# A windowed-attention block with a small per-channel MLP: the MLP's tokens laid on both halves of the partitions, without a fold matmul

**Profile.** One profiled execution on the slowest core, in us unless ns is written; L12 is line 12 of the kernel. 1 busy time (PEld: TensorE's weight loads), 2 busy tenths in 40 slices (PEclk: granted clock), 3 DMA queues, 4 the chain that ended last, 5 costly groups with the idle time before them and its releaser, 6 DMA issues.

```text
span 3653.6 us, 130939 instructions
## 1 busy us (share of the span) xinstructions
PE 3587.0 (98%) x44191; PEld 2311.5 (63%) x44191; DVE 2384.9 (65%) x7844; ACT 2373.1 (65%) x6846; POOL 1586.5 (43%) x4168
## 2 busy tenths in 40 slices
PE   8999999999999999999999999999999999999997
PEld 6666666666566666666666666666666666666664
DVE  4676666666666666666666766766766666666664
ACT  2666667667666666666666666666666676676663
POOL 3444444444444444444434444444434444444443
PEclk9999999999999999999999999999999999999998
DMA  4212222112222122122122121222121221221220
GB/s 169 64 57 73 64 65 73 60 62 73 65 64 72 54 69 79 54 69 72 53 75 66 54 73 61 69 73 64 57 79 60 63 73 58 71 73 57 64 72 33
DMA packets 222246, 247.24 MB, mean 68 GB/s; under 512 B 50945, under 2 KB 149249, under 8 KB 221522
## 3 DMA queue, kind: packets, MB, share of 16 engines
q1 hardware_dynamic: 221522, 238.22, 20.9%
HBM read 168.20 MB, written 35.82 MB: 56 GB/s over the span
## 4 chain that ended last, share of the span: by engine, by line
PE 95%; issue 2%; POOL 1%; DVE 1%; ACT 1%; DMA 0%; POOLq 0%; DVEq 0%; ACTq 0%; SPq 0%
PE d_bank L999 25%; PE pt_bank L1088 13%; PE d_bank L1007 13%; PE d_bank L1003 11%; PE s_bank L1031 10%; PE pv_bank L1113 10%; PE d_bank L1017 3%; PE d_bank L1010 3%; PE pv_bank L1116 3%; PE d_bank L992 2%; PE d_bank L1014 1%; PE pt_bank L1095 1%; PE s_bank L967 1%; POOL x L553 0%; DVE s_bank L810 0%
## 5 line engine op out<-in xcount | busy, mean ns | idle before, releaser
L681 ACT ACTIVATE pts<-pt_bank 128x512 f32<-128x512 f32 (+1 forms) x1024 | 596.7, 583 | 1062.5 <-PE pt_bank L1088 1061.2
L999 PE MATMUL d_bank<-ht,wqkv 128*128 128x256 f32 x4160 | 1096.0, 385 | 1.3 <-issue 1.3
L613 ACT ACTIVATE probs<-probs,negm 128x272 f32<-128x272 f32 (+1 forms) x2052 | 1037.2, 507 | 58.4 <-DVE negm L828 58.2
L544 POOL TENSOR_SCALAR_AFFINE_SELECT pts<-pts 128x256 f32<-128x256 f32 x896 | 377.4, 421 | 1571.5 <-ACT pts L681 1570.2
L999 PEld LDWEIGHTS d_bank<-ht,wqkv 128*128 128x128 f32 x4160 | 720.9, 190 | 240.2 <-issue 182.1
L828 DVE CUSTOM_DVE_ANT_0 probs<-s_bank,mask_none 128x272 f32<-128x272 f32 x1664 | 634.7, 437 | 56.9
L810 DVE COPY_PREDICATED s_bank<-beyond,s_bank 128x512 f32<-128x512 int8 x448 | 310.5, 693 | 544.5 <-PE s_bank L1031 542.9
L1088 PE MATMUL pt_bank<-ident,probs 128*128 128x128 f32 x3968 | 619.6, 277 | 31.1 <-issue 20.3
L1088 PEld LDWEIGHTS pt_bank<-ident,probs 128*128 128x128 f32 x3968 | 467.1, 141 | 268.9 <-issue 182.8
L546 POOL TENSOR_SCALAR_AFFINE_SELECT pts<-pts 128x256 f32<-128x256 f32 x1024 | 466.5, 456 | 258.7 <-ACT pts L681 257.6
L1007 PE MATMUL d_bank<-wo,ot 128*128 128x512 f32 x1040 | 525.2, 608 | 1.2 <-DVE tmp L853 1.2
(11 more groups left out here) (105 smaller groups left out, 3680.9 us busy)
## 6 DMA issues: line engine op xcount, KB each, us to landing
xin<-in_x SPq DMA_DIRECT2D x66, 512.0 KB, 4.9
x<-in_x SPq DMA_DIRECT2D x66, 512.0 KB, 3.7
out<-x SPq DMA_DIRECT2D x66, 512.0 KB, 2.8
xt<-in_x_t SPq DMA_DIRECT2D x64, 512.0 KB, 3.6
kw<-kw SPq DMA_DIRECT2D x64, 512.0 KB, 3.7
rts<-scr_r SPq DMA_DIRECT2D x1024, 32.0 KB, 1.9
scr_r<-rinvt SPq DMA_DIRECT2D x1024, 1.0 KB
spread<-scr_s SPq DMA_DIRECT2D x64, 256.0 KB, 3.2
```

What stands on the lines that cost most here:

```text
L544: pool.affine_select(out=pair[:, :, FAR, :], in_=pair[:, :, DIAG, :], compare_op=ALU.is_ge, fill=0.0, base=-1, pattern=[[0, 2], [-1, P]], ...
L613: act.activation(probs[:, h, lo:KEPT], probs[:, h, lo:KEPT], ACT.Exp, scale=-1.0, bias=negm[:, tile, h:h + 1], accum_out=sums[:, tile, h:h ...
L681: act.activation(pts[:, h:h + 2, lo:3, :], pt_bank[:, :].rearrange("p (a b n) -> p a b n", a=2, b=2)[:, :, lo - 1:2, :], ACT.Copy).then_in ...
L999: return pe.matmul(bk[:, gi * CH:(gi + 1) * CH], wqkv[:, k, col:col + P], ht[:, par, k, :], start=k == 0, stop=k == KD - 1)
```

**Starting point.**

- profiled execution, its own time: 3655.4 us
- its span: 3653.6 us
- TensorE matmul busy: 3587.0 us (98%)
- VectorE / ScalarE / GpSimd busy: 2384.9 us (65%) / 2373.1 us (65%) / 1586.5 us (43%)
- TensorE's granted clock, mean: 0.992
- chain that ended last: PE 95%, issue 2%, POOL, DVE and ACT 1% each
- TensorE's waits for a named engine or unexplained, longest in total: 20.3 us "issue" in 7 waits, 10.8 us for ScalarE's copy of the prefix transposes in 8

**Computes.**

```
h = layernorm(x) * (1 + ca) + sa
x = x + ga * attention(h)                  # out projection 512 -> 512
h = layernorm(x) * (1 + cb) + sb
s = h @ Win + bin                          # 512 -> 64
r = relu(s[..., None] * W1 + b1)           # 64 channels x 16 inner units
g = sum(r * W2, over the 16) + b2          # 64
x = x + gb * (g @ Wout + bout)             # 64 -> 512, gb: one row per batch
```

**Change tried.** The 128 partitions now hold the 64 channels of tile 0 above those of tile 1, with 128 tokens in the free direction, so that nothing is folded. The up projection is, for each of 4 slices of the contraction, two matmuls, each with 64 weight columns, that write the upper and the lower half of the partitions. Each of the 16 inner units is one ScalarE and one VectorE instruction over 128 columns (8 of each over 256 before), on slots 3 to 16 and 5 to 18 (3 to 8 and 4 to 9 before). The down projection of a tile takes all 128 rows, with weights that are zero in the other tile's half. bout is multiplied by the gate once per batch and added to the residual by GpSimd, one instruction per step in slot 11; b2 goes into the first accumulation. The order of the dense matmuls and their banks changes with it: the down projections stand among the QK2 and V2 matmuls.

```diff
-DENSE = [("OP0", 2, 86), ("UP", 4, 43), ("OP0", 2, 86), ("QK0", 8, 43), ("QK1", 8, 43), ("OP1", 2, 86), ("G", 1, 53),
-         ("OP1", 2, 86), ("V1", 2, 86), ("DN0", 1, 86), ("V1", 2, 86), ("QK2", 2, 43), ("DN1", 1, 86), ("QK2", 6, 43),
-         ("V2", 4, 86), ("QK3", 2, 43), ("T2a", 1, 44),
+DENSE = [("OP0", 2, 86), ("UP", 4, 25), ("OP0", 2, 86), ("QK0", 8, 43), ("QK1", 8, 43), ("OP1", 4, 86), ("V1", 4, 86), ("QK2", 5, 43), ("DN0", 1, 86), ("QK2", 3, 43),
+         ("V2", 1, 86), ("DN1", 1, 86), ("V2", 3, 86), ("QK3", 2, 43), ("T2a", 1, 44),
...
-BANKS = (("OP0", "QK1", "G", "V1", "DN1", "V2", "T2a", "T2b"), ("UP", "QK0", "OP1", "DN0", "QK2", "QK3"))
+BANKS = (("OP0", "QK1", "V1", "DN0", "V2", "T2a", "T2b"), ("UP", "QK0", "OP1", "QK2", "DN1", "QK3"))
...
-RELU_AT = [3, 3, 4, 5, 5, 6, 7, 8]
-ACC_AT = [4, 4, 5, 6, 6, 8, 8, 9]
+RELU_AT = [3, 3, 4, 5, 6, 7, 9, 11, 11, 12, 12, 13, 14, 15, 15, 16]
+ACC_AT = [5, 5, 6, 6, 8, 9, 10, 13, 13, 13, 14, 14, 17, 17, 18, 18]
...
-                     (9, "LN1"), (12, "Y"), *((z, f"Z{j}") for j, z in enumerate((18, 18, 24, 24))),
+                     (9, "LN1"), (12, "Y"), *((z, f"Z{j}") for j, z in enumerate((18, 21, 24, 24))),
...
-POOL_SLOTS = at_slots(*((8 * q + 6, f"K{q}") for q in range(QUADS)), *((END[x] + 1, x) for x in SUMS),
+POOL_SLOTS = at_slots((8, "GB"), (11, "BIAS"), *((8 * q + 6, f"K{q}") for q in range(QUADS)), *((END[x] + 1, x) for x in SUMS),
...
+            def bias(s):
...
+                pool.tensor_tensor(x2[:, s.k, :, :], x2[:, s.k, :, :], gbb[:, bass.ds(par, 1), :].to_broadcast([P, 2, D]),
+                                   ALU.add).then_inc(biased, 1)
...
-                    act.activation(relu[:, j % 4, :], st[:, :], ACT.Relu, bias=b1c[:, j:j + 1],
+                    act.activation(relu[:, j % 8, :], st[:, :], ACT.Relu, bias=b1c[:, j:j + 1],
...
-                    ins = dve.tensor_scalar(acc[:, :], relu[:, 0, :], w2c[:, 0:1], None, ALU.mult)
+                    ins = dve.tensor_scalar(acc[:, :], relu[:, 0, :], w2c[:, 0:1], b2c, ALU.mult, ALU.add)
...
-                elif name == "G":
-                    bk = s.item(name)[0]
-                    dve.wait_ge(*s.ready(name))
-                    dve.tensor_scalar(gt[0:M, :], d_bank[bk][0:M, 0:CH], b2c, None, ALU.add).then_inc(dense_free[bk], 1)
...
             def ffn_up(bk, k):
-                return pe.matmul(bk[:, 0:CH], win2[:, k, :], h2t[:, k, :], start=k == 0, stop=k == KD - 1)
-
-            def ffn_hidden(s, bk):
-                pe.wait_ge(acc_done, s.n(NJ, NJ))
-                return pe.matmul(bk[0:M, 0:CH], fold[:, :], acc[:, :], start=True, stop=True)
+                for t in range(2):
+                    rows = slice(t * M, (t + 1) * M)
+                    ins = pe.matmul(bk[rows, 0:P], win2[:, k, rows], h2t[:, k, t * P:(t + 1) * P],
+                                    start=k == 0, stop=k == KD - 1, skip_group_check=True)
+                return ins
 
             def ffn_down(bk, t):
-                return pe.matmul(bk[:, :], gt[0:M + 1, t * P:(t + 1) * P], wout65[:, :], start=True, stop=True)
+                return pe.matmul(bk[:, :], acc[:, :], wout2[:, t, :], start=True, stop=True)
...
                     elif name == "DN0":
-                        pe.wait_ge(*s.taken("G"))
+                        pe.wait_ge(acc_done, s.n(NJ, NJ))
```

More of the change, by code:

```diff
@@ L83 @@
 ACT_SLOTS = at_slots(*((END[x], x) for x in ORDER if x[0] in "TQV"),
-                     *((RELU_AT[j], f"U{j}") for j in range(8)), *((25 + 2 * h, f"M{h}") for h in range(2)))
+                     *((RELU_AT[j], f"U{j}") for j in range(16)), *((25 + 2 * h, f"M{h}") for h in range(2)))
 DVE_SLOTS = at_slots(*((8 * q + 6, f"I{q}") for q in range(QUADS)), *((8 * q + 4, f"N{q}") for q in range(QUADS)),
-                     *((ACC_AT[j], f"A{j}") for j in range(8)),
-                     *((aside(END[x]), x) for x in ("OP0", "G", "DN0", "OP1", "DN1", "UP")),
-                     (9, "LN1"), (12, "Y"), *((z, f"Z{j}") for j, z in enumerate((18, 18, 24, 24))),
+                     *((ACC_AT[j], f"A{j}") for j in range(16)),
+                     *((aside(END[x]), x) for x in ("OP0", "DN0", "OP1", "DN1", "UP")),
+                     (9, "LN1"), (12, "Y"), *((z, f"Z{j}") for j, z in enumerate((18, 21, 24, 24))),
                      (aside(END["OP1"] + 2), "LN2"), (aside(END["OP1"] + 5), "X2"))
-POOL_SLOTS = at_slots(*((8 * q + 6, f"K{q}") for q in range(QUADS)), *((END[x] + 1, x) for x in SUMS),
+POOL_SLOTS = at_slots((8, "GB"), (11, "BIAS"), *((8 * q + 6, f"K{q}") for q in range(QUADS)), *((END[x] + 1, x) for x in SUMS),
                       (10, "LN1"), (END["OP1"] + 3, "LN2"))
@@ L115, in attention_block @@
     M = win.shape[1]
-    NJ = w1.shape[1] // 2
-    assert 2 * M == P and WINDOW == CH and CB == 8 and DH == 32 and NJ == 8
+    NJ = w1.shape[1]
+    assert 2 * M == P and WINDOW == CH and CB == 8 and DH == 32 and NJ == 16
     x_rows = x.rearrange("b s d -> (b s) d")
@@ L131, in attention_block @@
         win2 = sb("win2", [P, KD, P])
-        fold = sb("fold", [P, M])
-        wout65 = sb("wout65", [M + 1, D])
+        wout2 = sb("wout2", [P, 2, D])
+        boutb = sb("boutb", [P, D])
+        gbb = sb("gbb", [P, 2, D])
         small = sb("small", [P, 3 * NJ + 2])
         w1c, b1c, w2c = small[:, 0:NJ], small[:, NJ:2 * NJ], small[:, 2 * NJ:3 * NJ]
-        binc, b2c = small[:, 3 * NJ:3 * NJ + 1], small[0:M, 3 * NJ + 1:3 * NJ + 2]
+        binc, b2c = small[:, 3 * NJ:3 * NJ + 1], small[:, 3 * NJ + 1:3 * NJ + 2]
         modt = sb("modt", [P, 4, KD, NB + 2])
@@ L188, in attention_block @@
         ot = sb("ot", [P, 2, G, P])
[L189 to L192, removed]
+        st = sb("st", [P, P])
+        relu = sb("relu", [P, 8, P])
+        acc = sb("acc", [P, P])
         cs = sb("cs", [P, 4, KD * NB])
@@ L225, in attention_block @@
         add_done, relu_ready, acc_done = sem("add_done"), sem("relu_ready"), sem("acc_done")
+        gbb_done, biased = sem("gbb_done"), sem("biased")
         stored = [sem(f"stored{i}") for i in range(2)]
@@ L319, in attention_block @@
         gate_rows = [tmp[0:NB, i, :] for i in range(2)]
-        SETUP_SILU, SETUP_MOD, SETUP_GATES, SETUP_DVE = 4, 6, 16, 23
+        SETUP_SILU, SETUP_MOD, SETUP_GATES, SETUP_DVE = 5, 7, 17, 22
         SETUP_PE = 6
-        W_LOADS = 14
+        W_LOADS = 16
         CONST = 20
         ZEROED = CONST + 2
-        EPI = ["UP", "OP0", "G", "OP1", "DN0", "DN1", "T2a", "T2b", "UP_", "G_", "DN0_", "DN1_"]
+        EPI = ["UP", "OP0", "OP1", "DN0", "DN1", "T2a", "T2b", "UP_", "DN0_", "DN1_"]
         def epi_item(name):
@@ L355, in _ @@
                 rows = slice(i * M, (i + 1) * M)
-                cols = slice(i * NJ, (i + 1) * NJ)
                 sp.dma_start(win2[:, :, rows], win.rearrange("(k p) n -> p k n", p=P)).then_inc(w_loaded, 16)
-                sp.dma_start(w1c[rows, :], w1[:, cols]).then_inc(w_loaded, 16)
-                sp.dma_start(b1c[rows, :], b1[:, cols]).then_inc(w_loaded, 16)
-                sp.dma_start(w2c[rows, :], w2[:, cols]).then_inc(w_loaded, 16)
+                sp.dma_start(w1c[rows, :], w1).then_inc(w_loaded, 16)
+                sp.dma_start(b1c[rows, :], b1).then_inc(w_loaded, 16)
+                sp.dma_start(w2c[rows, :], w2).then_inc(w_loaded, 16)
                 sp.dma_start(binc[rows, :], bin_.rearrange("(m a) -> m a", a=1)).then_inc(w_loaded, 16)
-            sp.dma_start(b2c, b2.rearrange("(m a) -> m a", a=1)).then_inc(w_loaded, 16)
-            sp.dma_start(wout65[0:M, :], wout).then_inc(w_loaded, 16)
-            sp.dma_start(wout65[M:M + 1, :], bout.rearrange("(a n) -> a n", a=1)).then_inc(w_loaded, 16)
+                sp.dma_start(b2c[rows, :], b2.rearrange("(m a) -> m a", a=1)).then_inc(w_loaded, 16)
+                sp.dma_start(wout2[rows, i, :], wout).then_inc(w_loaded, 16)
+            sp.dma_start(boutb[:, :], bout.rearrange("(o n) -> o n", o=1).to_broadcast([P, D])).then_inc(w_loaded, 16)
             sp.wait_ge(setup_dve, SETUP_GATES)
@@ L496, in _ @@
             pool.memset(scale2[:, :], 0.0).then_inc(const_done, 1)
+            pool.memset(gbb[:, :, :], 0.0).then_inc(gbb_done, 1)
             assert n[0] + 6 == CONST, n[0]
@@ L547, in split, with gate_bias @@
                                    pattern=[[0, 2], [1, P]], channel_multiplier=-1).then_inc(pts_ready, 1)
+            def gate_bias(s):
+                par = pool.snap((s.b + 1) % 2)
+                wait_apart(pool, (gates_loaded, s.b * 16 + (16 + CREDIT_G)))
+                pool.tensor_tensor(gbb[:, bass.ds(par, 1), :], gab[:, bass.ds(par, 1), 1, :],
+                                   boutb[:, :].unsqueeze(1), ALU.mult).then_inc(gbb_done, 1)
+            def bias(s):
+                par = pool.snap(s.f_col() % 2) if not isinstance(s.b, int) else NB % 2
+                wait_apart(pool, (gbb_done, s.b + (1 if s.first else 2)), (xn_ready, s.n(2, 4)),
```

(63 more changed lines are left out.)

**Forecast.** TensorE was taken to bound the kernel. From 3658 us, 91 us of matmul work went and 15 us were added (10 for TensorE waits, 5 after the loop), giving 3582 us, range 3562 to 3616.

**Outcome.** The edit saved 0.63% of the run time.

The changed kernel takes 3636.24 us, the median of 4 runs (3632.1 to 3639.7), against 3658.56 us before: a ratio of 0.9937, 95% interval 0.9924 to 0.9949. That is 22 us faster, where 76 were forecast, and outside the range. The profiled execution took 3639.7 us.

What follows compares the result with a forecast made beforehand.

Steps and rivals of the forecast that it cites:

- What bounds the kernel: Whole loop: TensorE, busy 3587.0 of 3653.6 us, bounds; a step shortens by what leaves it unless another engine becomes late.
- The removed work: TensorE in each step: fold matmul 0.58 us and paired up projection 0.85 us go, 1.43 us a step, 91 us.
- the pace of the value products: Up projection pairs: 0.22 us per round, as value products on quarters of the columns; four rounds 0.88 us instead of 1.73.
- TensorE waits of 0.15 us a step: Slots 11 to 16: crowded ScalarE evicts the one transpose bank late, so TensorE waits 0.15 us a step, 10 us.
- The longer units: Sixteen units over 128 columns: some 2 us more per step on ScalarE and VectorE each, with about 20 us free.
- The work after the loop: After the loop: longer unit chains add 5 us.
- The rival: Up projection pairs do not overlap, late transpose bank evictions cost TensorE 1.1 us a step: 3691 us; chance of slower 0.06.

**Why the prediction was wrong: the matmul time went, and waits took most of its place.**

**What bounds the kernel.** The prediction said that TensorE bounds it and that a step gets shorter by what leaves TensorE, as long as no other engine becomes late. The first half holds. The condition is what failed: three small waits took back most of the gain (0.91 of 1.28 us in a regular step, the third to seventh of a batch). With all three taken out (one query/key matmul moved, two matmuls moved ahead of the prefix transposes, GpSimd's bias addition cut to 8 columns, so that most of the bias is left out) the kernel took 3572.7 us instead of 3636.24, 63.5 us less, and a regular step 0.98 us less. These waits are the main cause of the small gain. Not all of the 63.5 us had been lost by the change: in the first steps of the batches the kernel before had waited 10.8 us for ScalarE's copy of the prefix transposes, at another slot, and with the three edits 0.4 us of such waits are left. And not all of the loss is explained: TensorE's unexplained waits at the seven changes of batch are 20.3 us before, 24.3 in the changed kernel and 26.7 with the three edits.

**The removed work.** The prediction took 1.43 us a step, 91 us, for the fold and the paired up projection. It was 1.28 us, 82 us. The fold's 0.58 us was right. The pairs do run side by side, but take 1.03 us and not the 0.88 that the pace of the value products gave; where the other 0.15 us goes was not tested. The Trainium skill's page "TensorEngine Tiling (Array Packing)", in the section "Key Properties", says that changing the tiling mode drains the engine; the trace shows the 0.15 us and not its cause.

**TensorE waits of 0.15 us a step.** This is the step that failed: the term was mis-sized, 0.91 us of a regular step where 0.15 had been allowed, and its cause was misplaced. The prediction had put down 10 us in all, for late evictions because ScalarE is crowded in slots 11 to 16. The waits were these:

- One query/key matmul less stood ahead of the second pair of LayerNorm transposes. ScalarE's chain before them stayed as long as it was, 3.26 us from the slot 28 transposes in both kernels, so that matmul's 0.43 us became a wait. With one matmul moved to stand ahead of them again the kernel took 3609.56 us, 26.7 us less. ScalarE was no later there than before.
- GpSimd's bias, the new addition over 1024 elements, had been given no price. It runs 2.36 us, and one VectorE accumulation beside it took up to 2394 ns, where the median of all is 352 ns. That made the softmax maxima late, then ScalarE's copy of the prefix transposes, then TensorE. Cut to 8 columns, the addition no longer did this, the longest accumulation was 568 ns, and the kernel took 3605.49 us, 30.8 us less. Between the two profiled executions, 36 us apart, 20 us lie in the first steps of the eight batches and most of the rest in the 0.29 us of every regular step.
- Where only one matmul of 512 columns (0.86 us) stood between two users of the one transpose bank, TensorE lost 0.12 us, since the next user came 0.93 us after that matmul's start, just behind ScalarE's copy of the bank. The kernel before had no such place, the changed one three a step. Moving one matmul ahead at each of two of them gave 3621.18 us, 15.1 us less. The third, in slot 17, was not tried.

**The longer units.** The prediction put some 2 us more a step on each of ScalarE and VectorE and said that there was room. ScalarE's share was 2.8 us (482.0 us over 66 rounds, 64 in the loop and 2 behind it, against 298.5), since half the length saves only 108 of 591 ns. VectorE's was 3.7 us as the kernel ran (507.8 us with the first unit of each step, against 265.8) and 1.8 us once GpSimd's addition was short (385.6 us). There was room: when the three waits were gone, all sixteen units were still there. The Trainium skill's page "VectorE: DVE Perf Modes", in the section on the TRN2 errata, says that VectorE and ScalarE instructions with sources in SBUF pay a fixed extra cost each; a part that does not shrink with the length agrees with the medians here, 352 against 485 ns on VectorE and 483 against 592 on ScalarE for half the columns.

**The work after the loop.** The prediction added 5 us for longer unit chains there. From its first up projection to the end it took 42.4 us, against 48.8 before.

**The rival.** The way to the slower side needed pairs that do not overlap. They overlap, and that is settled by 1.03 us for eight matmuls of 128 columns, against 1.73 for the four of 256 columns that they replace. Its other half, TensorE waiting on the transpose bank, is the kind of wait that did come.

**What to carry to other kernels.**

Work that leaves the bounding engine is a full gain only where no chain of fixed length runs beside it: for each wait that just fits, count what stands between its two ends before and after the reshuffle, since one matmul moved across such a place was worth 26.7 us of 3636. Automatic placement by weights moves such matmuls without anybody choosing to. An instruction added to an idle engine is priced by what it holds up elsewhere, here 30.8 us for an addition whose own engine was busy 49% of the time.

**What the runs showed of the hardware that was not expected.**

- A two-input GpSimd addition of 2.36 us stopped a two-input VectorE instruction for nearly as long: 3.31 us for three accumulations beside it, 1.26 us with the addition cut short. The Trainium skill's page "SBUF — State Buffer", in the section "Who interferes with whom", says that a VectorE instruction with two SBUF inputs contends with a GpSimd instruction that reads SBUF, and that contention for the ports that the two share is an exclusive lock; the trace agrees, with a longest accumulation of 2394 ns against a median of 352.
- A matmul's wait can be missing from the list of waits: 15 us came back from places that it does not name, and were found by the starts of successive records.
